# Layer weights loaded by quarters of the freed expert slot, and tile 1 turned in the middle of the first layer product

**Trace summary.** One profiled execution on the slowest core, in us unless ns is written; L12 is line 12 of the kernel. 1 busy time (PEld: TensorE's weight loads), 2 busy tenths in 40 slices (PEclk: granted clock), 3 DMA queues, 4 the chain that ended last, 5 costly groups with the idle time before them and its releaser, 6 DMA issues.

```text
span 1057.3 us, 13183 instructions
## 1 busy us (share of the span) xinstructions
PE 901.8 (85%) x4141; PEld 694.7 (66%) x4142; DVE 590.9 (56%) x581; ACT 470.1 (44%) x427; POOL 216.1 (20%) x196
## 2 busy tenths in 40 slices
PE   2684769579477299999999999999993999999997
PEld 2443435345344287888888888888882788887885
DVE  7969999999996899594000003300005344555543
ACT  6979989989983612222232222222224222112220
POOL 3000101001000143354223322332211211222200
PEclk8686879879766589999999999999996999999999
DMA  8413343213044649775222223522227344444410
GB/s 236 133 51 133 122 148 139 83 62 141 21 161 178 241 156 319 259 261 217 99 90 88 79 99 127 178 79 100 80 80 268 120 147 167 167 167 166 151 65 40
DMA packets 50504, 148.43 MB, mean 140 GB/s; under 512 B 15600, under 2 KB 15600, under 8 KB 50288
## 3 DMA queue, kind: packets, MB, share of 16 engines
q1 hardware_dynamic: 32480, 82.73, 22.6%
q0 software_dynamic: 12384, 45.98, 12.6%
q10 hardware_dynamic: 5616, 19.41, 4.6%
HBM read 106.32 MB, written 45.45 MB: 144 GB/s over the span
## 4 chain that ended last, share of the span: by engine, by line
PE 70%; DVE 16%; ACT 6%; issue 4%; DMA 2%; DVEq 0%; ACTq 0%; POOL 0%; POOLq 0%
PE main L1228 60%; DVE qrow L926 7%; PE psg L1228 3%; DVE buckets L907 3%; PE pst L1370 3%; PE psl L1228 2%; ACT buckets L690 2%; ACT buckets L685 2%; PE pst L1424 1%; DVE wslots L1084 1%; DVE mask L902 1%; DMA par<-n_L_cond_scaling_factors 1%; DVE qrow L917 1%; ACT raw L630 1%; PE pst L1319 1%
## 5 line engine op out<-in xcount | busy, mean ns | idle before, releaser
L1228 PE MATMUL main<-wslots,split 128*128 (+1 forms) x2496 | 589.0, 394 | 3.4 <-DVE wslots L1049 2.2
L1228 PEld LDWEIGHTS main<-wslots,split 128*128 128x128 f32 x2496 | 466.2, 189 | 102.9 <-issue 7.6
L762 ACT COPY yout<-main 128x1024 f32<-128x1024 f32 x36 | 36.5, 1013 | 300.0 <-PE main L1228 300.0
L1228 PE MATMUL main<-raw,stage 128*128 128x512 f32 x288 | 139.7, 643 | 11.6 <-DVE qrow L926 8.6
L1084 DVE CAST wslots<-stage 128x1024 fp32r<-128x1024 f32 x48 | 42.7, 890 | 176.3 <-PE main L1228 174.5
L565 POOL TENSOR_TENSOR split<-gring,split 128x1024 fp32r<-128x1024 f32 x34 | 83.6, 2460 | 247.5 <-ACT gring L756 247.5
L1228 PEld LDWEIGHTS main<-raw,stage 128*128 128x128 f32 x288 | 58.9, 210 | 81.7 <-issue 69.4
L926 DVE COPY_PREDICATED qrow<-mask,buckets 128x2048 f32<-128x2048 uint8 x39 | 97.2, 2492 | 0.7
L1095 DVE TENSOR_TENSOR wslots<-wslots 128x1088 fp32r<-128x1088 f32 x8 | 9.9, 1296 | 133.6 <-ACT wslots L828 133.6
L685 ACT ACTIVATE buckets<-xa,par 128x2048 int32<-128x2048 f32 x40 | 80.4, 2011 | 0.0
L690 ACT ACTIVATE buckets<-buckets,par 128x2048 f32<-128x2048 int32 x40 | 79.8, 2005 | 0.0
(11 more groups left out here) (206 smaller groups left out, 931.3 us busy)
## 6 DMA issues: line engine op xcount, KB each, us to landing
stage<-in_L_ffn_expert_w SPq DMA_DIRECT2D x48, 512.0 KB, 5.3
y_dram<-yout ACTq DMA_DIRECT2D x36, 512.0 KB, 2.6
q_dram<-qrow SPq DMA_DIRECT2D x8, 1024.0 KB, 4.6
raw<-in_L_ffn_expert_w SPq DMA_DIRECT2D x16, 512.0 KB, 5.3
stage<-in_x SPq DMA_DIRECT2D x16, 512.0 KB, 5.1
out<-yout SPq DMA_DIRECT2D x16, 512.0 KB, 2.6
xa<-in_x SPq DMA_DIRECT2D x7, 1024.0 KB, 6.4
m_dram<-mev POOLq DMA_DIRECT2D x8, 544.0 KB, 3.0
```

The costliest lines, as they stand in the source:

```text
L762: nc.scalar.copy(yout[:, b, :], main[:, b, :]).then_inc(y_out, 1)
L1228: return nc.tensor.matmul(o, l, r, start=start, stop=stop)
```

**Timings so far.**

| | us |
|---|---|
| median of three runs (lowest, highest) | 1059.28 (1058.97, 1059.8) |
| the profiled execution | 1059.1 |
| its span, first to last instruction | 1057.3 |
| TensorE busy in it | 901.8 (85%) |
| VectorE busy | 590.9 (56%) |
| ScalarE busy | 470.1 (44%) |
| GpSimd busy | 216.1 (20%) |
| mean granted TensorE clock | 0.909 |

**Computes.**

```
x = x + ffn0(cond0(x))        # cond0: quantise each value by its bucket of 8 thresholds
                              # ffn0: top 2 of 8 experts by x @ gate_w, softmax weights,
                              #       sum of w_e * (x @ expert_w[e])
x = x + ffn1(cond1(x))        # cond1: x @ W.T + bias + scale * (x @ A.T) @ B.T (LoRA, adapter by sequence)
                              # ffn1: dense = h @ weight.T + bias, kept where
                              #       softmax(h @ centroids.T / 0.1) > 0.01 selects row and cluster
```

**Modification.**

**The load.** SyncE waits for each quarter of expert 6's last tile by itself and then loads the pieces whose place in the slot that quarter has freed: piece 0 after the first, 1 and 2 after the second, 3 and 4 after the third, 5 to 7 after the last (`M_PART`). The four numbers come from the table `freeat`, which gets one more column; `fills` and its VectorE instruction go. Four pieces may be in flight instead of two.

**The order.** VectorE makes tile 0's low part ahead of tile 1's sum. TensorE starts the first product once tile 0's low part is there, waits for each weight piece at its use, and transposes tile 1 after the first half of that product, into `main` buffer 1 in place of `pst`; ScalarE and VectorE read tile 1 from there. For this the first pair is written out apart from the loop on TensorE and ScalarE.

```
+M_PART = (0, 1, 1, 2, 2, 3, 3, 3)
@@ sync
-            need = sp.value_load(fills[0:1, 0:1], min_val=1, max_val=PARTS * MT + 1)
-            sp.wait_ge(tile_done, need)
             sp.wait_ge(m_store, 16 * KC)
-
-            for k in range(KC):
-                if k >= 2:
-                    sp.wait_ge(m_in[k % 2], 16 * (k // 2))
-                sp.dma_start(w2part(wf, 1)[:, k, :], m_dram[:, k, :]).then_inc(m_in[k % 2], 16)
+            for k, part in enumerate(M_PART):
+                if k == 0 or part > M_PART[k - 1]:
+                    need = sp.value_load(freeat[0:1, part, E:E + 1], min_val=1, max_val=PARTS * MT + 2)
+                    sp.wait_ge(tile_done, need)
+                    sp.sem_inc(m_room, 1)
+                if k >= 4:
+                    sp.wait_ge(m_in[k % 4], 16)
+                sp.dma_start(w2part(wf, 1)[:, k, :], m_dram[:, k, :]).then_inc(m_in[k % 4], 16)
@@ scalar: high, the weight copies and the pairs
-                nc.scalar.copy(split[:, b, 0, :, :], pst[:, :, :]).then_inc(x1_hi, 1)
+                second = isinstance(t, int) and t == 1
+                nc.scalar.copy(split[:, b, 0, :, :], spread(main[:, 1, :]) if second else pst[:, :, :]).then_inc(x1_hi, 1)
...
-                act.wait_ge(m_in[k % 2], 16 * (k // 2 + 1))
+                act.wait_ge(m_in[k % 4], 16 * (k // 4 + 1))
...
-            with act.Fori(0, NT // 2 - 1) as i:
+            pair(0, True)
+            with act.Fori(1, NT // 2 - 1) as i:
@@ vector: routing tables, low, the first two tiles
-            V.tensor_scalar(fills[:, :], ends[:, E - 2:E - 1], float(PARTS), 1.0, ALU.mult, ALU.add)
...
-                V.tensor_scalar(freeat[:, j, 2:E], sc[:, 0, 0:E - 2], float(j + 2 - PARTS), 1.0, ALU.add, ALU.max)
+                V.tensor_scalar(freeat[:, j, 2:E + 1], sc[:, 0, 0:E - 1], float(j + 2 - PARTS), 1.0, ALU.add, ALU.max)
...
-                V.tensor_tensor(split[:, b, 1, :, :], pst[:, :, :], splitf[:, b, 0, :, :],
-                                ALU.subtract).then_inc(x1_lo, 1)
+                second = isinstance(t, int) and t == 1
+                V.tensor_tensor(split[:, b, 1, :, :], main[:, 1, :].rearrange("p (k c) -> p k c", k=KC) if second
+                                else pst[:, :, :], splitf[:, b, 0, :, :], ALU.subtract).then_inc(x1_lo, 1)
...
+            low(0, 0)
             total(0, 1, 1)
-            low(0, 0)
             low(1, 1)
@@ tensor: turn_x1, product1, pair, the start of the layer stage
+                second = isinstance(t, int) and t == 1
                 for k in range(KC):
-                    last = nc.tensor.transpose(pst[:, k, :], gring[:, b, k * P:(k + 1) * P], ident[:, :])
+                    last = nc.tensor.transpose(main[:, 1, k * P:(k + 1) * P] if second else pst[:, k, :],
+                                               gring[:, b, k * P:(k + 1) * P], ident[:, :])
...
+                    if isinstance(t, int) and t == 0:
+                        pe.wait_ge(m_lo, k + 1)
...
-                product1(2 * i, 0)
+                if isinstance(i, int) and i == 0:
+                    product1(0, 0, 0, KC // 2)
+                    turn_x1(1, 1)
+                    product1(0, 0, KC // 2)
+                else:
+                    product1(2 * i, 0)
...
             turn_x1(0, 0)
-            pe.wait_ge(x1_lo, 1)
-            turn_x1(1, 1)
-            pe.wait_ge(m_lo, KC)
-            with pe.Fori(0, NT // 2 - 1) as i:
+            pair(0, True)
+            with pe.Fori(1, NT // 2 - 1) as i:
```

More of the change, by code:

```diff
@@ L166, in build @@
         mt_need = sb("mt_need", [P, MT], I32)
-        freeat = sb("freeat", [P, PARTS, E], I32)
-        fills = sb("fills", [P, 1], I32)
+        freeat = sb("freeat", [P, PARTS, E + 1], I32)
         toku = sb("toku", [P, MT], U32)
@@ L240, in build @@
         m_store = sem("m_store")
+        m_room = sem("m_room")
         x_first = sem("x_first")
@@ L287, in build @@
         m_lo = sem("m_lo")
-        m_in = [sem(f"m_in{i}") for i in range(2)]
+        m_in = [sem(f"m_in{i}") for i in range(4)]
         xc_in = [sem(f"xc_in{i}") for i in range(2)]
```

**After the run.** Change in run time: -0.4%.

| | before | changed |
|---|---|---|
| median, us (lowest to highest) | 1059.8 (1058.97 to 1060.32, 7 runs) | 1055.34 (1054.58 to 1057.47, 7 runs) |
| ratio of the runs, 95% interval | | 0.996 (0.995 to 0.997) |
| the profiled execution, its span | 1059.1, 1057.3 | 1057.26, 1055.4 |

The changed kernel is 4.2 us faster by the ratio (0.4%, interval 3.2 to 5.3 us); the forecast was 2.4. The time, 1055.34, lies 0.14 us inside the low edge of the range that was given.

A forecast was written before the change was run, and what follows sets the result against it. It took TensorE's stop between the last expert tile and the layer stage, with VectorE's queue order late, as the bound. 1059.1 - 0.55 - 1.87 = 1056.7, plus 0.2 for the median: 1056.9; range 1055.2 to 1058.6 us.

The forecast's parts named there:

- The load as cover, not as bound: Layer weights' load before ScalarE's copies: issuing it earlier is worth 0 directly, since copies start at 802.15 either way.
- Rival 3: Layer weights' load was the bound: ScalarE's copies start up to 1.9 us sooner, time 1055.0; chance 4%.
- The y store and the gathers: Last y store lands in about 2.6 us, gathers go earlier, second half of tile 0's sum gains 0.55 us.
- Rival 2: Last y store is no faster, its delay not being the load's: gain 1.87 us, time 1057.4; chance 8%.
- Tile 0's low part first: VectorE makes tile 0's low part before tile 1's sum, so TensorE restarts sooner: 1.87 us.
- Transposes in the middle: Tile 1's transposes inside the first product: moved, not removed, 0 saved; low part ready 3.1 us before the heads' product.
- Rival 5: TensorE still waits for tile 1, at its transposes in the product, as long as before: 1059.3; chance 5%.
- The clock: TensorE after its restart: low clock level lasts 3.2 us, as before the change.
- rival 1: TensorE's clock returns no sooner in the run, low level 5.6 us: gain 1.2, time 1058.1; chance 14%.
- signs that I had named for being wrong: Moved copy start, TensorE waiting at middle transposes or before heads' product, clock back later than 3.2 us, longer layer pairs.
- The sum: From last expert tile into the layer stage: 0.55 and 1.87 us together gain 2.4, median 1056.9.
- Rival 4: TensorE's loop outgrows its sequencer, six jumps back each fetch code, 15.6 us less 2.4: 1072.5; chance 6%.

The follow-up runs named there:

- before_look1: The kernel before, unchanged, run again for a second profile: 1059.77 us.
- order_only: The changed kernel with the old load (all eight pieces after the whole tile, two in flight), new order kept: 1057.24 us, ratio 0.9977 to the kernel before.
- early_turn: The changed kernel with tile 1's transposes ahead of the first product instead of in its middle: 1056.88 us, ratio 0.9968 to the kernel before.
- table_only: The kernel before with only freeat one column wider, fills and its VectorE instruction gone, SyncE waiting by the table: 1059.18 us, ratio 0.9986.
- table_wide: The kernel before with freeat one column wider and filled, fills and its instruction kept: 1059.55 us, ratio 0.9994.
- fills_kept: The changed kernel with the fills tile and its VectorE instruction put back, read by nobody: 1057.65 us, ratio 0.9966 to the kernel before.

**Why the prediction was right, and where it was off.**

**The load as cover, not as bound: right.** ScalarE's first copy comes 3.2 us after the last expert matmul with the load early or late, behind the last branch of its loop. Rival 3 falls. A late load does hold the last pieces up in some executions (before_look1, order_only), but by some 0.3 us a piece, and the chains of both run through the store and a gather.

**The y store and the gathers: right mechanism, size off.** The term was 0.55 us, from the single wait of 0.73 in the earlier trace rows. Measured over six profiles with the late load and eight with the early one it is 14.47-13.18=1.3 us. I took the one row of a contended transfer as if it were a constant. It was one of the milder ones: waits of 0.55, 0.61, 1.10, 1.11 and 1.74 stand beside it in other profiles, and in several of these VectorE waited for the first gather as well. The prediction also held the first half of the sum fixed. It was not: its row names a gather as what ended the idle time before it, and it starts 11.78 us after the last expert matmul in place of 12.00. The gathers were expected in 4.0 to 4.7 us and took 4.9 at the least. With the store at 2.6 us in every profile with the early load, Rival 2 falls.

**Tile 0's low part first: right.** The term was 1.87. From the sum's second half to the second start: 812.95 to 820.49, 7.54, before (the same within 0.01 in both further profiles of it), and 811.66 to 817.37, 5.71, after: 1.83. By early_turn this holds only together with the next edit.

**Transposes in the middle: right.** Nothing waits for them, and the low part of tile 1 (827.92 to 829.15) is 3.1 us ahead of the heads' product (832.29), as worked out. Rival 5 falls.

**The clock: the term carried over was too small on both sides.** I kept 1.7 us for the low clock. From second start to heads' product the kernel before took 13.50 in the first profile, but 14.24 and 14.63 in the next two; the changed one 14.92, 14.42 and 14.19. Against 11.78 at full clock that is 1.7, 2.5 and 2.9 us before, 3.1, 2.6 and 2.4 after. In the pair of first profiles rival 1 was what happened (1.4 us given back, I had priced it at 1.2), and with it one of the signs that I had named for being wrong: the clock returned 6.1 us after the restart, not 3.2, and the heads' product came 14.92 us after it, not 13.5. Over the five profiles with late load and old order (table_only 14.50, table_wide 14.41) and the three of the changed kernel the means are 14.26 and 14.51, and only 0.25 is given back. The place of the clock's return is not tied to the run, since it lay at 823.5 in one execution of the changed kernel and near 820.7 in another, 6.1 and 5.0 us after their restarts.
The Trainium skill (TensorE: Matmul & The Clock Gate, Part 1) says that the check runs free of the kernel and the return shifts; the traces agree, with 13.50 to 14.63 us for the same work.

**The sum.** In the border the five late-load, old-order profiles have a mean of 36.10 and the three of the changed kernel (fills_kept counted in) 33.41: 2.7 us, where 2.42 was forecast. In these same eight profiles the load's part is 14.31-13.19=1.1, the order's 1.8, and the clock takes 0.25 back. That the sum came so close is partly luck, since the load was taken too small and the clock's part left out, and the first pair of profiles alone shows 1.25. It explains the forecast, not the whole result. By the ratio the kernel gained 4.2 us (3.2 to 5.3). The rest, some 1.5 us, is not in the border of these profiles, nor behind it: from the heads' product to the end of the span all fourteen take 223.0 to 223.5 us. Ahead of it the last expert matmul ends at 798.27 on average in the five and 797.85 in the three, 0.4 us. The eight profiled executions themselves differ by 3.1 us on average (1059.52 against 1056.42), which border and this 0.4 make up. The last 1.1 us lie between these executions and the other executions of their kernels, and may be no more than which executions were profiled.

**What was missing.** The prediction went through the load, the order and the transposes and left out the one edit ahead of the border, the instruction that goes from the routing. It had no term at all. table_only gives it 1.5 us (0.2 to 2.8), which would close the sum; but it is not shown, since the profiles put no more than 0.3 us there within a spread of 3, and no mechanism is known. Its duration is 0.14 us; if it is worth more, that can't be read from its own row.

**Rival 4** (code): 15 and 10 instruction packets against 14 and 10, and the layer pairs are as long as before: from heads' product to heads' product it is 860.96-832.29=28.67 us, against 862.66-833.99=28.67 in the kernel before. It falls.

**What to carry to other kernels.**

Before pricing the removal of a contended transfer, take several executions: one profile gives one draw of it, and the gain is often in the draws that this one did not show. Read off a stretch between two fixed events of one profile rather than the difference of two spans; here, once the load was early, that stretch repeated within 0.04 us where spans of one kernel spread by 3. And go through every edit of the diff, the small one far from the place that the change is about too. Where a gain in the median exceeds what the profiles show, ask first whether the profiled executions were typical.

Where TensorE must stand idle and come back to a long product, matmuls of the product's own form in the gap can be worth their place, if they end before the data arrives.

**What the runs showed of the hardware.**

With 544 KB pieces of the load still in flight, a 512 KB store took 4.5 to 5.7 us to land in six profiles; with the load over, 2.6 in eight. The gathers that followed took 4.0 to 6.7 us in the former and 4.7 to 6.3 in the latter.

TensorE needed 3.9 us from its last expert matmul to the first of these extra ones, with only the unused iterations of its tile loop in between in its program; ScalarE needed 2.1 us from its last output copy to the first weight copy, which holds the issue of its last store and its own unused iterations.
